# Reordering the steps and the first stage of an eight-core attention and feed-forward kernel

### What is the reference?

```python
# x: (4, 512, 128) f32; H = 16 heads of 64
def block(x):
    x = x + layernorm(attn(layernorm(x)))
    x = x + layernorm(ffn(layernorm(x)))
    return x

def attn(x):
    q = (ln(x, lnq_s, lnq_b) @ Wq + bq)      # k, v likewise, 128 -> 1024 = 16 x 64
    scores = einsum('bhqd,bhkd->bhqk', q, k) / sqrt(128)
    mask = triu(full((S, S), -999.0), k=S - 1)
    att = softmax(scores + mask) @ v
    h = att @ Wo + bo + x
    return gelu(ln(h, lnm_s, lnm_b) @ W1 + b1) @ W2 + b2 + h

def ffn(x):                                   # ternary weights times a scale per output
    h = silu(x @ w1.T * w1_s) * (x @ w2.T * w2_s)
    h = gelu(h @ h1.T * h1_s)
    h = gelu(h @ h2.T * h2_s)
    return h @ w3.T * w3_s
```

### What does the change do?

The first stage: x is normed and turned in two halves; 20 unread products stand at its start where 34 stood, and further groups of 4 or 8 between its parts; the queries of pair 0 come before its keys; the second tile of maxima of pair 0 gets two banks of its own from the ring; the key and query weights are loaded and split in two parts, the first of them ahead of the value weights. One value tile, not two, stands ahead of the loop, and the queries of pair 1 are projected in step 0.

The loop: the maxima are turned behind the second shifted scores (and the value tile), ahead of the attention's turning and the second value products; the maxima products of pair i+1 stand behind the first shifted scores of pair i; keys and queries are projected for pair i+2, in two places, not for pair i+3; VectorE norms pair i-2 at the start of step i, not pair i-1 near its end, and ScalarE and VectorE take keys and queries in the places that go with it. The last low part of the probabilities goes from GpSimd to VectorE. The output projection of four pairs stands in step 6, and a group of 6 unread products ahead of the last turning is left out.

```diff
-START_PRODUCTS, FILL_PRODUCTS, NORM_PRODUCTS, TWO_NORMS_PRODUCTS = 34, 6, 13, 24
+START_PRODUCTS, FIRST_PRODUCTS, FILL_PRODUCTS, NORM_PRODUCTS, TWO_NORMS_PRODUCTS = 16, 4, 6, 13, 24
-LOW_IN_STEP = {**{i: () for i in range(9)}, 6: (0,), 7: (1,), 8: (2, 3)}
+LOW_IN_STEP = {**{i: () for i in range(9)}, 5: (0,), 6: (1,), 7: (2,), 8: (3,)}
-V_IN_STEP = {**{i: () for i in range(9)}, 0: (3,), 1: (4,), 2: (5,), 3: (6,), 4: (7,)}
+V_IN_STEP = {**{i: () for i in range(9)}, 0: (2, 3), 1: (4,), 2: (5,), 3: (6,), 4: (7,)}
-PROJECTED = {6: ((0, 1), (2,)), 7: ((3, 4), (5,)), 8: ((), (6,))}
+PROJECTED = {6: ((0, 1, 2, 3), ()), 7: ((4,), ()), 8: ((5,), (6,))}
...
@block.sync
-                sp.dma_start(wv[:], a["wv"]).then_inc(s["wv_in"], 16)
-                sp.dma_start(wqk[:, 1, :], a["wk"]).then_inc(s["wk_in"], 16)
-                sp.dma_start(wqk[:, 0, :], a["wq"]).then_inc(s["wq_in"], 16)
-                sp.wait_ge(s["wv_in"], 16)
+                for part, (first, end) in enumerate(W_PARTS):
+                    if part:
+                        sp.dma_start(wv[:], a["wv"]).then_inc(s["wv_in"], 16)
+                    sp.dma_start(wqk[:, 1, first:end], a["wk"][:, first:end]).then_inc(wk_in[part], 16)
+                    sp.dma_start(wqk[:, 0, first:end], a["wq"][:, first:end]).then_inc(wq_in[part], 16)
+                sp.wait_ge(wq_in[-1], 16)
...
@block.tensor
-                turn_identity(START_PRODUCTS)
-                pe.wait_ge(s["z_made"], 1)
-                for bank in (ZT_DVE, ZT_ACT):
-                    for t in range(KT):
-                        ins = pe.transpose(ps[:, bank, tile(t)], z[:, t, :], ident[:])
-                    ins.then_inc(s["z_turned"], 1)
+                turn_identity(START_PRODUCTS + FIRST_PRODUCTS)
+                for part in range(2):
+                    pe.wait_ge(s["z_made"], part + 1)
+                    for bank in (ZT_Q, ZT_K, ZT_V)[part:]:
+                        for t in (2 * part, 2 * part + 1):
+                            ins = pe.transpose(ps[:, bank, tile(t)], z[:, t, :], ident[:])
+                        if part or bank == ZT_Q:
+                            ins.then_inc(s["z_turned"], 1)
+                turn_identity(FIRST_PRODUCTS)
                 first_pair()
                 pe.wait_ge(s["bound_parts"], 1)
                 pe.matmul(ps[:, BOUND, 0:1], ones[:], w_top[:], start=True, stop=True).then_inc(s["bound_out"], 1)
+                turn_identity(FIRST_PRODUCTS)
+                score_maxima(0, 0)
+                score_maxima(0, 1)
                 value_tile(0)
-                score_maxima(0, 0)
-                value_tile(1)
-                score_maxima(0, 1)
+                pe.wait_ge(s["q2_made"], 1)
+                turn_identity(2 * FIRST_PRODUCTS, QB)
                 keys(1)
-                queries(1)
+                turn_identity(FIRST_PRODUCTS, QB)
                 turn_maxima(0)

                 for i in STEPS:
-                    if is_pair(i + 1) and i > 0:
-                        score_maxima(i + 1, 0)
                     if is_pair(i):
                         shifted(i, 0)
                     if i == 0:
-                        value_tile(2)
-                        keys(2)
-                        queries(2)
-                        score_maxima(1, 0)
+                        queries(1)
+                        value_tile(1)
+                        pe.wait_ge(s["v_scales_set"], 1)
+                        turn_identity(FIRST_PRODUCTS, PV)
+                    if is_pair(i + 1):
+                        score_maxima(i + 1, 0)
                     if is_pair(i - 1):
                         values(i - 1, 0)
-                    if i in PROJECTED and PROJECTED[i][0]:
+                    if is_pair(i + 2):
+                        keys(i + 2)
+                    if i in PROJECTED:
                         project(PROJECTED[i][0])
                     if is_pair(i + 1):
                         score_maxima(i + 1, 1)
-                    if is_pair(i - 2):
-                        turn_att(i - 2)
                     if is_pair(i):
                         shifted(i, 1)
                     if i == PAIRS:
                         turn_identity(FILL_PRODUCTS, SC + 1)
                     for n in V_IN_STEP[i]:
                         value_tile(n)
+                    if i == 0:
+                        turn_identity(2 * FIRST_PRODUCTS, PV)
+                    if is_pair(i + 1):
+                        turn_maxima(i + 1)
+                    if is_pair(i - 2):
+                        turn_att(i - 2)
                     if is_pair(i - 1):
                         values(i - 1, 1)
-                    if is_pair(i + 1):
-                        turn_maxima(i + 1)
-                    if is_pair(i + 3):
-                        keys(i + 3)
-                        queries(i + 3)
-                    if i in PROJECTED:
+                    if is_pair(i + 2):
+                        queries(i + 2)
+                    if i in PROJECTED and PROJECTED[i][1]:
                         project(PROJECTED[i][1])
-                    if i == PAIRS:
-                        turn_identity(FILL_PRODUCTS)
...
@block.vector
+                queries_lo(0)
                 keys_lo(0)
-                queries_lo(0)
                 maxima(0, 0)
-                dve.wait_ge(s["v_scales_set"], 1)
+                maxima(0, 1)
+                value_scales()
+                shift_rows(0)
                 values_lo(0)
-                maxima(0, 1)
-                values_lo(1)
-                shift_rows(0)
                 keys_lo(1)
-                queries_lo(1)
...
                 for i in STEPS:
+                    if is_pair(i - 2):
+                        normalise(i - 2)
+                    if i == PAIRS:
+                        last_lo()
+                    if is_pair(i + 1):
+                        queries_lo(i + 1)
                     if i == 0:
-                        values_lo(2)
-                        keys_lo(2)
-                        queries_lo(2)
+                        values_lo(1)
                     if is_pair(i + 1):
                         maxima(i + 1, 0)
-                    if is_pair(i + 2) and i > 0:
-                        keys_lo(i + 2)
-                        queries_lo(i + 2)
-                    for n in LOW_IN_STEP[i]:
-                        low_bits_of(n)
                     if is_pair(i + 1):
                         maxima(i + 1, 1)
-                    if is_pair(i - 2):
-                        attention_out(i - 2)
                     for n in V_IN_STEP[i]:
                         values_lo(n)
-                    if is_pair(i - 1):
-                        normalise(i - 1)
                     if is_pair(i + 1):
                         shift_rows(i + 1)
+                    if is_pair(i - 2):
+                        attention_out(i - 2)
+                    if is_pair(i + 2):
+                        keys_lo(i + 2)
+                    if i == 0:
+                        residual_base()
+                    for n in LOW_IN_STEP[i]:
+                        low_bits_of(n)
+                normalise(PAIRS - 1)
                 attention_out(PAIRS - 1)
...
+                def last_lo():
+                    dve.wait_ge(s["phi_made"], 2 * PAIRS)
+                    dve.tensor_tensor(plo[LAST % 2][:, 1, 1, :], p32[:, 1, 1, :], phi[LAST % 2][:, 1, 1, :], ALU.subtract)\
+                       .then_inc(s["plo_last"], 1)
```

More of the change, by code:

```diff
@@ L169, in build @@
         ffn_in = [sem(f"ffn_in{n}") for n in range(len(LOW_PARTS))]
+        wk_in, wq_in = ([sem(f"{n}_in{part}") for part in range(len(W_PARTS))] for n in ("wk", "wq"))
         asked, rooted = ({k: sem(f"{n}_{k}") for k in NORMS} for n in ("asked", "rooted"))
@@ L323, in values @@
                         pe.wait_ge(s["norm_made"], j)
-                    pe.wait_ge(s["plo_made"], 4 * j + 2 * c + 2)
+                    if (j, c) == (LAST, 1):
+                        pe.wait_ge(s["plo_made"], 4 * j + 3)
+                        pe.wait_ge(s["plo_last"], 1)
+                    else:
+                        pe.wait_ge(s["plo_made"], 4 * j + 2 * c + 2)
                     for h in A_B:
@@ L569, in queries_in, with weights_hi @@
                        .then_inc(s["q1_made"], 1)
+                def weights_hi(part):
+                    first, end = W_PARTS[part]
+                    for n, arrived, made in ((1, wk_in, "wkh_made"), (0, wq_in, "wqh_made")):
+                        act.wait_ge(arrived[part], 16)
+                        act.activation(wqkh[:, n, first:end], wqk[:, n, first:end], ACT.Copy).then_inc(s[made], 1)
+                queries_in(0)
                 keys_in(0)
-                queries_in(0)
                 act.wait_ge(s["zk_made"], 1)
@@ L576, in _ @@
                 act.activation(zqh[:], zq[:], ACT.Copy).then_inc(s["zqh_made"], 1)
[L577 to L583, removed]
+                weights_hi(0)
+                weights_hi(1)
```

(93 more changed lines are left out.)

72 lines of the change are left out of this document (38 added, 34 removed).

### What did one profiled run look like?

One profiled execution on the slowest core, in us unless ns is written; L12 is line 12 of the kernel. 1 busy time (PEld: TensorE's weight loads), 2 busy tenths in 40 slices (PEclk: granted clock), 3 DMA queues, 4 the chain that ended last, 5 costly groups with the idle time before them and its releaser, 6 DMA issues.

```text
span 128.4 us, 2634 instructions; the slowest of 8 cores (123.4 to 128.4 us)
## 1 busy us (share of the span) xinstructions
PE 103.4 (80%) x1037; PEld 80.0 (62%) x1037; DVE 76.3 (59%) x160; ACT 64.1 (50%) x104; POOL 53.9 (42%) x57
## 2 busy tenths in 40 slices
PE   0698967939799898998989699895997999899700
PEld 0696436526497657777667597784854647889500
DVE  0445797174385765947749586639442563966850
ACT  0314872642769578675796754667003503853100
POOL 1120396070067746277463777667021140633320
PEclk9999995586899999999999999999999999999955
DMA  3999999997000000000000000000000000000001
GB/s 85 218 283 204 286 335 294 393 427 305 1 0 0 8 3 0 5 0 0 5 0 0 5 0 5 0 0 3 5 0 0 0 0 5 0 0 0 8 5 41
DMA packets 3454, 9.40 MB, mean 73 GB/s; under 512 B 624, under 2 KB 1776, under 8 KB 3440
## 3 DMA queue, kind: packets, MB, share of 16 engines
q1 hardware_dynamic: 2576, 8.65, 20.1%
q10 hardware_dynamic: 864, 0.55, 3.0%
HBM read 6.19 MB, written 0.13 MB: 49 GB/s over the span
## 4 chain that ended last, share of the span: by engine, by line
PE 47%; DVE 17%; issue 14%; ACT 10%; POOL 5%; DMA 3%; POOLq 1%; DVEq 0%; ACTq 0%
PE ps L309 9%; PE ps L365 6%; PE ps L369 4%; PE ps L454 4%; PE ps L282 3%; ACT val L556 3%; PE ps L268 3%; DVE k L729 3%; PE ps L353 3%; DMA ident<-in_ident 3%; PE ps L313 3%; ACT p L542 2%; DVE shift L750 2%; PE ps L343 2%; DVE val L773 2%
## 5 line engine op out<-in xcount | busy, mean ns | idle before, releaser
L659 POOL TENSOR_TENSOR plo<-p,phi 128x512 f16<-128x512 f32 x32 | 36.4, 1160 | 32.2 <-ACT phi L549 32.2
L542 ACT ACTIVATE p<-ps 128x512 f32<-128x512 f32 x32 | 17.4, 595 | 21.3 <-PE ps L313 20.0
L741 DVE TENSOR_REDUCE negp<-ps 128x2 f32<-128x1024 f32 x16 | 19.6, 1225 | 5.5 <-PE ps L285 4.2
L309 PE MATMUL ps<-q,k 64*128 64x256 f32 x192 | 18.7, 307 | 1.5 <-DVE shift L750 0.8
L549 ACT ACTIVATE phi<-p 128x1024 f16<-128x1024 f32 x16 | 16.9, 1054 | 0.9
L309 PEld LDWEIGHTS ps<-q,k 64*128 64x128 f32 x192 | 15.2, 199 | 3.0 <-issue 2.9
L332 PE MATMUL ps<-val,phi 128*128 128x65 f16 x128 | 13.4, 193 | 1.7 <-POOL plo L659 1.7
L332 PEld LDWEIGHTS ps<-val,phi 128*128 128x128 f16 x128 | 11.7, 96 | 4.3 <-issue 3.0
L365 PE MATMUL ps<-ident 128*128 128x128 f32 x64 | 10.4, 325 | 4.3 <-DMA ident<-in_ident 4.3
L773 DVE SCALAR_TENSOR_TENSOR val<-ps,v_scales,val 128x512 f16<-128x512 f32 x8 | 6.0, 750 | 13.2 <-ACT val L556 13.1
L282 PE MATMUL ps<-k,q 64*128 64x512 f32 x32 | 8.0, 492 | 6.9 <-DVE shift L750 4.3
(11 more groups left out here) (133 smaller groups left out, 195.6 us busy)
## 6 DMA issues: line engine op xcount, KB each, us to landing
wf<-in_wf SPq DMA_DIRECT2D x3, 768.0 KB, 10.6
wfr<-wf SPq DMA_DIRECT2D x3, 768.0 KB, 9.8
wv<-in_wv SPq DMA_DIRECT2D x1, 512.0 KB, 7.2
wqk<-in_wk SPq DMA_DIRECT2D x1, 512.0 KB, 8.5
wqk<-in_wq SPq DMA_DIRECT2D x1, 512.0 KB, 10.6
wf<-in_wf SPq DMA_DIRECT2D x1, 512.0 KB, 13.1
wo<-in_wo SPq DMA_DIRECT2D x1, 512.0 KB, 12.2
wfr<-wf SPq DMA_DIRECT2D x1, 512.0 KB, 9.1
```

The source lines that it names most:

```text
L309: pe.matmul(ps[:, bank, t * OWN_TOKENS:(t + 1) * OWN_TOKENS], w[HEAD[h], u, tile(kt)], m[HEAD[h], u, :], start=n == 0, stop=False)
L542: act.activation(p32[:, c, h, :], ps[:, st_bank("s", n), :], ACT.Exp, scale=1.0 / ROOT)\
L659: pool.tensor_tensor(plo[j % 2][:, c, h, :], p32[:, c, h, :], phi[j % 2][:, c, h, :], ALU.subtract)\
L741: dve.tensor_reduce(negp[:].rearrange("p (h w) -> p h w", h=2)[:, :, t], ps[:, SC:SC + 2, :], AX, ALU.max, negate=True).then_inc(s["max_ma ...
```

### How fast was the old version?

| | before |
|---|---|
| median of 3 runs | 129.65 us (129.32 to 130.75) |
| the profiled execution's own time | 130.21 us |
| its span, slowest core (core 3) | 128.4 us |
| spans of the eight cores | 123.4 to 128.4 us |
| busy in the span: PE, PEld, DVE, ACT, POOL | 103.4, 80.0, 76.3, 64.1, 53.9 us |

### Faster or slower?

Change in run time: +2.8%.

The changed kernel is slower: 133.7 us (median of 4 runs, 133.02 to 134.12) against 129.91 us (4 runs), a ratio of 1.028 with a 95% interval of 1.021 to 1.036. In some executions the cores of one die run at a lower granted clock, whatever the kernel, and such an execution is left out of every median and ratio given here, so an experiment of four executions may rest on two or three.

What follows compares the result with a forecast made beforehand. The slowest core sets the time, held by a falling clock and by TensorE and VectorE waiting for each other. Four cuts sum to 6.7 us, to 123.0; about 1.5 us from the clock gives 121.5 us, range 118.0 to 125.5.

Steps and rivals of the forecast that it cites:

- third term: In the loop steps: turning maxima earlier and moving keys and queries hides the shift, 0.7 us a step, about 3.2 us.
- fewer unread products at the start, and turning z by halves: At the start: 20 unread products instead of 34, and z turned by halves, take about 1.8 us off the chain.
- its rival: First stage: 28 products delay needed work, value weights arrive late, clock still falls; about 131 us, slower given 0.06.
- moving the queries of pair 1 behind the turned maxima: Before the loop: the queries of pair 1, 0.62 us on the chain, come later; about 0.6 us gained.
- the first two terms: First stage: fewer start products with z by halves, about 1.8 us; pair 1's queries later, about 0.6 us.
- the last low part on VectorE, in parallel with GpSimd: At the end: one of GpSimd's last two low parts, 2.29 us in a row, goes to VectorE; about 1.1 us gained.
- the unread products may keep the clock up in the first stage: First stage, slow cores: unread products may hold the clock, worth up to 4.5 us, about 1.5 us expected.
- Its way to a slower kernel: First stage: 28 products delay needed work some 5 us, value weights hold VectorE 1 to 2 us; about 131 us, chance 0.06.

### Why was the prediction wrong?

The prediction said 121.5 us (118.0 to 125.5) and gave slower 6 chances in 100; the kernel took 133.7 us, 2.8% more than before. The main cause of the outcome is the order of VectorE's work in the last steps. The change puts each of the four scans of the feed-forward weights (three of 1.74 us and one of 1.21) at the end of a step, behind the attention that TensorE now turns late, and the norming of the next pair's attention behind the scan. The value products wait for that norm. The step to the last shift grew from 7.30 to 8.72 us, and the stretch from it to the addition behind the output projection from 13.59 to 15.5 us, and to 17.1 us where TensorE's wait of 2.16 us was followed by a lower clock. That is 3.3 to 4.9 us. With the scans put back alone the kernel took 129.3 us, with the attention turned early again alone 127.7 us, with both 127.2 us, and the stretch behind the last shift took 13.3, 13.2 and 13.3 us on every core, so it is one delay with two ways out. Of the 1.42 us in the step to the last shift the two together take back 0.83; the rest stays open.

The failed step of the prediction is its third term, the 3.2 us from turning the maxima earlier, and with it the way the whole loop was summed. Step by step:

- The prediction said that fewer unread products at the start, and turning z by halves, take 1.8 us off the chain. On the slowest core VectorE began to read the turned z at 9.90 us instead of 11.20, so 1.3 us came off; but the gain did not last. The value weights now arrive behind four other loads, at 13.0 us on core 2, and VectorE waits for them 1.4 to 2.3 us on all eight cores ahead of the parts of the bound, on which TensorE's stream hangs; on the slowest core before it did not wait for them. The prediction had this wait, of 1 to 2 us, only in its rival. On core 2 TensorE stood for 2.7 us, and its clock was 0.56 of full speed from 16 to 23 us. With the value weights loaded first, the slowest core came to the shift of pair 1 at 29.8 instead of 34.3 us, and the kernel took 130.8 us.
- It said that moving the queries of pair 1 behind the turned maxima gains 0.6 us. On the cores whose clock was full from 16 to 23 us the shift of pair 0 starts at 18.65 to 19.27 us (four cores, median 18.8), against 18.65 to 20.01 before (seven cores, median 19.7): the first two terms together brought about 0.9 us of the 2.4 there, and on the slowest core it starts later, at 23.5 us against 19.8.
- It said that turning the maxima earlier hides the shift and takes each step from 8.1 to TensorE's own work, about 7.3 us, for 3.2 us in all. This is the step that failed. The three steps from the shift of pair 2 to that of pair 5 take 24.47 us after and 24.37 before. The shift does not wait for the turning of the maxima alone: on VectorE it stands behind the value tile's low part, that behind ScalarE's high part and that behind both exponentials, and this was left as it was. Turned early, the maxima were ready 1.3 us before the shift that used them (49.16 and 50.48 us, in the lines below). What was gained ahead of the next shifted scores went into keys (0.78 us) and maxima of the next pair, which now stand between the two halves of the shifted scores, inside the chain. And in the changed kernel the queries wait, in three steps 1.4 us each, for the attention that is taken out behind the shift. The prediction took an estimate of TensorE's work for the length of a step, and did not follow the order of VectorE and ScalarE, where the diff moves most of the calls. Core 2 of the changed kernel, first TensorE and then VectorE:

```profile
48.89 0.27 PE L301 MATMUL ps<-ident,negp 128*128 128x128 f32 x1
51.49 0.36 PE L238 MATMUL ps<-zqh,wqkh 128*128 128x256 f32 x1 [1.39 <-DVE attT L796]
```

```profile
49.81 0.75 DVE L803 SCALAR_TENSOR_TENSOR val<-ps,v_scales,val 128x512 f16<-128x512 f32 x1 [1.51 <-ACT val L574]
50.48 0.41 DVE L780 TENSOR_TENSOR shift<-ps,picks 128x256 fp32r<-128x256 f32 x1
```

- It did not price the residual's base at all: 2.05 us of VectorE, now between the shift of pair 1 and the maxima of pair 2. That step grew by 1.28 us, and moving the base between two later maxima took 1.10 of them away. In its new place the base also became slower: before, its two subtractions took 0.59 us, in the changed kernel they run beside a subtraction of GpSimd and take 1.70. The difference is 1.11 us, so by estimate a base of its old length would not have lengthened the step; no run put it there at its old length.
- It said that the last low part on VectorE, in parallel with GpSimd, gains 1.1 us. The part itself ran in parallel, but the last scans then held the end in its place. Even with the scans put back where they stood, the stretch from the last shift to the addition is 13.3 us against 13.59, 0.3 us won: the scans take 2.29 us on the chain right behind the last low part. The chain of core 7, with the scans and the early turning of the attention both put back, shows it:

```profile
81.80 0.69 DVE plo L808
82.49 2.29 DVE low_size L815 x2
```

- It said that the unread products may keep the clock up in the first stage, for about 1.5 us. The stretch from the shift of pair 0 to that of pair 1 takes 10.75 us on all eight cores, against 11.5 to 14.9 before. This is the real gain of the change, 0.75 us on a core with full clock and up to 4.1 on the slowest, and it is why the medians of the cores stand 3 us ahead at the shift of pair 1. The 0.75 us do not come from the products: without them five cores still took 10.75 us. The rest is the clock, and the products are its likely cause and not its shown one: without them three cores of the one profiled execution took 12.8 to 14.4 us at half the clock (two of them on one die, where a clock lowered from elsewhere would look the same), and in the profiled executions of the six kernels that keep them no core did. The gain shows in no span, because the early wait for the value weights goes with a lower clock ahead of the shift of pair 0 on the slowest cores, and the later steps lose more.
- Its way to a slower kernel came nearest, with about 131 us: the late value weights and the lower clock on the slowest core are in it. It counted 28 further products, where the kernel has 32, and put some 5 us on them, which the run without them does not bear out (the shift of pair 0 at best 1 us earlier). The scans that stand ahead of the norm are in none of its terms.

The sum of the slowest cores closes: 0.4 us gained up to the shift of pair 1, then 1.3 lost in the next step, 0.3 in the steps to pair 6, 1.4 in the step to the last shift, 1.9 behind it, and 0.6 gained behind the addition (34.5 and 34.0 us), together 3.9 us, which is 132.3 less 128.4.

The place of a scan in VectorE's list is a dependency like any other: behind a scan that starts at 84.69 us and takes 1.74 the norm starts at 86.36 us, and with the scan moved away it starts after 0.19 us of waiting for the value products. The Trainium skill says in "PSUM — Partial Sum Buffer", section "Engine vs sequencer instructions", that the queues of ScalarE, VectorE and GpSimd are strictly first in, first out. The traces agree.

### What carries over to other kernels?

When a diff reorders several engines, follow one step of the loop through the new order on each of them before adding up gains: a moved operation takes over the waits of all that now stands ahead of it in its engine's list, and hiding one wait shows nothing if the next one in the ring ends at the same time. Put work that nobody waits for soon (scans, bases) directly ahead of an operation that waits for another engine anyway, never ahead of one that the busiest engine waits for. And compare such kernels by the distances between repeated marks, core by core: behind the shift of pair 1 most of these agreed within 0.04 us on eight cores, where the spans of the same cores spread by 3.4 us (128.9 to 132.3).

### What did the runs show of the hardware?

Some instructions of VectorE took three to seven times as long while GpSimd worked. The clearest case is the residual's base, whose two subtractions take 1.70 us on all eight cores of the changed kernel, where GpSimd computes a low part, and 0.59 or 0.60 us on all eight cores of the kernel before and of the one with the base moved. Core 2 of the changed kernel, then core 2 with the base moved, where it falls between two stretches of GpSimd:

```profile
35.26 1.70 DVE L821 TENSOR_SCALAR xb<-x,mv,ry 128x128 f32<-128x128 f32 x2
34.59 2.28 POOL L684 TENSOR_TENSOR plo<-p,phi 128x512 f16<-128x512 f32 x2 [3.79 <-ACT phi L567]
```

```profile
40.93 0.59 DVE L821 TENSOR_SCALAR xb<-x,mv,ry 128x128 f32<-128x128 f32 x2
37.98 2.29 POOL L684 TENSOR_TENSOR plo<-p,phi 128x512 f16<-128x512 f32 x2 [1.48 <-ACT phi L567]
41.91 1.16 POOL L684 TENSOR_TENSOR plo<-p,phi 128x512 f16<-128x512 f32 x1 [1.64 <-ACT phi L567]
```

In the same way a multiplication of one element per partition on VectorE took 1.11 and 1.15 us instead of 0.16 on cores 2 and 3 of the changed kernel, where the late value weights moved it into GpSimd's subtraction. Core 2, first VectorE and then GpSimd:

```profile
13.04 1.22 DVE L746 TENSOR_REDUCE w_top<-wv 128x1 f32<-128x1024 f32 x1 [2.33 <-DMA wv<-in_wv]
14.29 1.11 DVE L747 TENSOR_TENSOR w_top<-w_top,zb 128x1 f32<-128x1 f32 x1
```

```profile
14.13 1.26 POOL L676 TENSOR_TENSOR zkl<-zk,zkh 128x512 fp32r<-128x512 f32 x1 [6.39 <-ACT zkh L598]
```

It ends at 15.40 us, with the subtraction at 15.39. On core 7 it starts at 13.4 us, ahead of the subtraction's 14.16, and takes 0.16 us; on core 1 it starts at 14.0 us into a subtraction that began at 13.32, and takes 0.56. The Trainium skill has this in "SBUF — State Buffer", section "Who interferes with whom": a VectorE instruction with two inputs in SBUF contends with a GpSimd instruction that reads SBUF, and the order of issue decides which of the two blocks. These cores agree with that for the multiplication; no run here changed it alone.

TensorE's wait behind this multiplication is 0.9 us on cores 6 and 7 and 2.7 on cores 2 and 3: the load that came 0.9 us later (13.0 instead of 12.2 us) and the multiplication that took 0.95 us longer add up to it. After waits of 0.8 to 1.2 us (cores 0, 5, 6, 7) the clock from 16 to 23 us is 1.00, after 1.5 us (core 4) 0.88, and after 2.7 us (cores 1, 2, 3) 0.77, 0.56 and 0.76. On core 2 the shift of pair 0 starts 4.7 us later than on core 7. With the value weights loaded first the clock is 1.00 in this window on all eight cores.
